# Splitting the expert weights early and storing them in memory, and summing fourth powers of the last batch on TensorE from 32-bit data

## The chip, the cores and the metric

One core of one Trainium2 chip runs the whole program. The metric is the device time of one execution in microseconds (us); the kernel before took 1666.25 us, the median of three runs (1665.62 to 1667.73). Engines are named as in the profile: PE is TensorE, DVE is VectorE, ACT is ScalarE, POOL is GpSimd, SP is SyncE, which here only issues DMAs.

## The reference, cut to what matters

The input has 4 batches. Each becomes 4096 tokens of 256 features: a tokenizer (overlapping patches, a Fourier transform, a matrix), then one layer of attention and one mixture of experts, each behind a layer norm and with a residual.

```python
q = q - mean(q); k = k - mean(k)                      # over the 256 features
k2 = l2_normalize(k*k / (sum(k*k) + 1e-7), axis=tokens)
q2 = l2_normalize(q*q / (sum(q*q) + 1e-7), axis=features)
kv = einsum('bnc,bnd->bcd', k2, v)                    # one 256x256 matrix per batch
attn = v + einsum('bnc,bcd->bnd', q2, kv) / sqrt(N)
h = h + attn @ W_out + b_out
out = tokens + sum over the 2 best of 8 experts of rw[e] * (gelu(tokens @ w1[e] + b1[e]) @ w2[e] + b2[e])
```

The norm of `q2` of one token is the root of the sum of the fourth powers of its 256 queries. Those sums are one part of the change. The other part is the 16 matrices w1[e] and w2[e] (256x256 each, 32-bit in memory), which the kernel uses as pairs of 16-bit matrices: a high part, and a low part that holds what the high part left out.

## The kernel before, in words

The 16384 tokens are 128 tiles of 128 tokens, 32 to a batch (`ALL` = 128, `TILES` = 32). A first long stage works in `STEPS` = 181 steps; in step s every engine does its piece of work for several tiles at once, each at a different point of its way. Which work stands in which step, and in which order, is written out by hand in one loop per engine, and the engines run through these orders independently, held together by semaphores.

- Steps 0 to 127 embed tile s (`embed`, 24 matmuls on PE), ACT copies the result out (`keep_h`, L818), then come layer norm, the transposed tile, the keys and the sum over tokens (`turn`, `keys`, `add_kx`) some steps behind. SP loads the input (`load_x`) and spills each embedded tile to memory (`spill`).
- Forty steps behind (`LEAD` = 40, u = s - 40) the attention of tile u follows: `product_1` and `product_2` on PE, `add_attention` on DVE (L1214 is its first instruction, for tile u - 1), the second layer norm (`normalise_2`, `finish_rows` on ACT, `xn2_low` on DVE, L1233), the transposed row (`turn_2`, `keep_turned`), the router (`route`, `choose`, `ranks`, `place`) and at last `scatter` on POOL (L1532), which writes the finished rows into a list per expert in memory. SP loads the embedded tile back (`load_h`) three steps ahead.
- Queries go by groups of four tiles, G = 0 to 31. `queries` (PE) stands in step 4G + 36, `squares` and `fourth_powers` (ACT, L847, 128x1024 in one instruction) at the end of step 4G + 37. In step 4G + 38 POOL adds the two halves of the fourth powers (`sum_q4`, L1521), ACT copies the sum to a high part (`q4_high`, L854) and POOL subtracts to get a low part (`q4_low`, L1526); for G = 0 alone these two are on DVE (L1178, L1182). In step 4G + 39 `sum_norms` on PE adds over the partitions with eight matmuls, high and low part for each of four tiles, against a column of ones, all of type fp32r (L547, L548). ACT takes the root in step 4G + 40 (`root_norms`), and DVE inverts it.
- In the order of step 4n + 2, DVE does, one behind another: `add_attention`, `xn2_low`, `q2_low` (L1187), `choose` (its last instructions are L1251 and L1254, the one-hot rows `hot`); PE's `ranks` in the next step waits for `hot`, and PE's `sum_norms` stands right behind `ranks`.
- From step 128 on nothing is embedded. The memory on the chip that the embedding used is then given to the experts' weights `w_1` and `w_2`. SP loads them in steps 136 to 143 in eight pieces of two matrices of 128x1024 elements (`load_piece`, into `stage`, which lies in the later output buffer `y_all`); ACT makes the high part in steps 137 to 144 (`weights_high`, L893) behind `fourth_powers` and ahead of the next step's `normalise_2`, and DVE the low part (`weights_low`, L1281) as the last instruction of the same step. `load_piece(j)` waits for the low part of piece j - 3, so SP's later `load_h` wait there too.
- After step 180 the expert stage works through 142 blocks of 256 rows, 71 of every token's first choice and then 71 of the second: `load_block`, `turn_block`, `up`, `gelu`, `split_g`, `down`, and `add_block` (L1545), which writes rows into `out` with an indirect DMA, in the second half adding to what is there. The first block is loaded when the last rows are scattered.

The lines of the helper `three` (L278 to L280) carry most matmuls.

Of the kernel before, what the change touches and what calls it, by code (L numbers as in the profile page):

```python
# [5 lines left out]
F32 = mybir.dt.float32  # L6
# [9 lines left out]
P = 128  # L16
B, C, T, V = 4, 64, 512, 64
D = 256
# [33 lines left out]
LATE_COUNT = STEPS - 4  # L52
YR = 6
SETUP_LOADS = 17
UC = 3
# [4 lines left out]
def build(nc, a, out):  # L60
    ctx = ExitStack()
    with ctx:
# [6 lines left out]
        xs_rows = [nc.dram_tensor(f"xs_rows{x}", (E * CAP, XR // 2), F32, kind="Internal").ap() for x in range(2)]  # L69
        h_rows = nc.dram_tensor("h_rows", (B * NT, D), F32, kind="Internal").ap()  # L70
# [120 lines left out]
        stage = [y_all[:, 4 * D * n:4 * D * n + 4 * D] for n in range(3)]  # L191
# [9 lines left out]
        b2_at = h_b[:].rearrange("p t d -> p (t d)").rearrange("p (j x) -> p j x", j=3)  # L201

# [48 lines left out]
        stage_in = [sem(f"stage_in{n}") for n in range(3)]  # L251
# [40 lines left out]
        def pieces_at(s):  # L292

            return [s] if 0 <= s < 8 else []
# [60 lines left out]
        def _(sp):  # L355
# [42 lines left out]
            def load_piece(j):  # L398
                if j == 0:
                    sp.wait_ge(h_made, ALL)  # L400
                    sp.wait_ge(kx_added, ALL)
                    sp.wait_ge(k4_added, ALL)
                    for n in range(HA):
                        sp.wait_ge(h_spilled[n], 16 * (ALL // HA))
                    sp.dma_start(spare[:], a["c_spare"]).then_inc(spare_in, 16)
                if j >= 3:
                    sp.wait_ge(w_lo_made, j - 2)
                w, e = ("w_1", "w_2")[j % 2], j // 2 * 2
                sp.dma_start(stage[j % 3].rearrange("p (e c d) -> p e c d", e=2, c=DC), a[w][:, e:e + 2])\
                  .then_inc(stage_in[j % 3], 16)  # L410
# [42 lines left out]
            for s in range(STEPS):  # L453
                u = s - LEAD
                if 0 <= s - 1 < ALL:
                    spill(s - 1)
                if s + 8 < ALL:
                    load_x((s + 8) // 4, (s + 8) % 4)
                if s == 2:
                    sp.dma_start(b2_at[:, 0:2, :], a["b_2"].rearrange("p (j e) d -> p j (e d)", j=2)).then_inc(b2_in, 16)  # L460
                if 0 <= u + 3 < ALL:
                    load_h(u + 3)
                for j in pieces_at(s - ALL - 8):
                    load_piece(j)
            for n in SLOTS:
                slot(n)
# [6 lines left out]
        def _(pe):  # L473
# [66 lines left out]
            def sum_norms(G):  # L540
                pe.wait_ge(q4_split, G + 1)
                pe.wait_ge(q2_made, G + 1)
                if G % CHUNKS == 0:
                    pe.wait_ge(m_ready, G // CHUNKS + 1)
                for t in range(4):
                    o = s4_at[:, 2 * t:2 * t + 2]
                    pe.matmul(o, q4_hi[:, t * P:t * P + P], ones_r[:, :], start=True, stop=False)  # L547
                    mm = pe.matmul(o, q4_lo[:, t * P:t * P + P], ones_r[:, :], start=False, stop=True)  # L548
                mm.then_inc(s4_made, 1)
# [125 lines left out]
            def up(n, e):  # L675
                if n == 0:
                    pe.wait_ge(w_lo_made, 8)
                    pe.wait_ge(row2_made, E)
                    pe.wait_ge(xn2T_made, ALL)
                    pe.wait_ge(p2_used, ALL)  # L680
                    pe.wait_ge(p1_used, ALL)
                xT_ready(pe, n)
                if n >= 2:
                    pe.wait_ge(gelu_made, n - 1)
                for f in range(DC):
                    for d in range(DC):
                        w_hi, w_lo = [w_1[:, x, ds(e, 1), d, f * P:f * P + P].rearrange("p o n -> p (o n)")
                                      for x in range(2)]
                        mm = three(pe, half(1 + n % 2, f), w_hi, w_lo, xT[n % UC][:, d, :], xT[n % UC][:, 2 + d, :],
                                   d == 0, d == 1)  # L690
                mm.then_inc(up_made, 1)
# [69 lines left out]
        def _(act):  # L761
# [81 lines left out]
            def fourth_powers(G):  # L843
                act.wait_ge(q2_made, G + 1)
                if G >= 1:
                    act.wait_ge(q4_summed, G)
                act.activation(q4[:].rearrange("p c t -> p (c t)"), q2[:, G % 2].rearrange("p c t -> p (c t)"), ACT.Square)\  # L847
                   .then_inc(q4_made, 1)
# [29 lines left out]
            def finish_rows(t):  # L878
                act.wait_ge(xn2_made, t + 1)
                if t >= RING:  # L880
                    act.wait_ge(rows_stored[t % RING], 32 * (t // RING))
                act.activation(xrow[:, t % RING, 0:D], xn2_32[:, t % 2, :], ACT.Copy).then_inc(xn2_hi_made, 1)
# [7 lines left out]
            def weights_high(j):  # L890
                act.wait_ge(stage_in[j % 3], 16 * (j // 3) + 16)
                w, e = (w_1, w_2)[j % 2], j // 2 * 2
                act.activation(w[:, 0, e:e + 2].rearrange("p e c d -> p (e c d)"), stage[j % 3], ACT.Copy, scale=WS)\  # L893
                   .then_inc(w_hi_made, 1)
# [60 lines left out]
            for s in range(STEPS):  # L955
# [46 lines left out]
                if s % 4 == 2 and 0 <= u + 2 < ALL:  # L1002
                    q4_high((u + 2) // 4)
                for j in pieces_at(s - ALL - 9):
                    weights_high(j)
# [6 lines left out]
        def _(dve):  # L1012
# [265 lines left out]
            def weights_low(j):  # L1278
                w, e = (w_1, w_2)[j % 2], j // 2 * 2
                dve.wait_ge(w_hi_made, j + 1)  # L1280
                dve.scalar_tensor_tensor(out=w[:, 1, e:e + 2].rearrange("p e c d -> p (e c d)"), in0=stage[j % 3], scalar=WS,  # L1281
                                         in1=w[:, 0, e:e + 2].rearrange("p e c d -> p (e c d)"),
# [129 lines left out]
            for s in range(STEPS):  # L1412
# [22 lines left out]
                if s < LEAD and s % 4 == 2 and 0 <= u + 2 < ALL:  # L1435
                    sum_q4((u + 2) // 4)
# [35 lines left out]
                if s < LEAD and s % 4 == 2 and 0 <= u + 2 < ALL:  # L1472
                    q4_low((u + 2) // 4)
# [4 lines left out]
                for j in pieces_at(s - ALL - 9):  # L1478
                    weights_low(j)
# [6 lines left out]
        def _(pool):  # L1486
# [32 lines left out]
            def sum_q4(G):  # L1519
                pool.wait_ge(q4_made, G + 1)  # L1520
                pool.tensor_tensor(q4s[:], q4[:, 0, :], q4[:, 1, :], ALU.add).then_inc(q4_summed, 1)  # L1521

            def q4_low(G):
                pool.wait_ge(q4_summed, G + 1)
                pool.wait_ge(q4_hi_made, G + 1)
                pool.tensor_tensor(q4_lo[:], q4s[:], q4_hi[:].bitcast(F32), ALU.subtract).then_inc(q4_split, 1)  # L1526

# [22 lines left out]
            for s in range(STEPS):  # L1550
# [5 lines left out]
                if s >= LEAD and s % 4 == 2 and 0 <= u + 2 < ALL:  # L1556
                    sum_q4((u + 2) // 4)
                if 0 <= u - 13 < ALL:
                    scatter(u - 13)
                if s >= LEAD and s % 4 == 2 and 0 <= u + 2 < ALL:  # L1560
                    q4_low((u + 2) // 4)
# [76 lines left out]
```

## Time and profile before

| | us |
|---|---|
| median of 3 runs | 1666.25 |
| the profiled execution, its own time | 1665.36 |
| its span, first to last instruction | 1663.5 |

The profiled execution is 0.9 us below the median; 1.9 us of it lie around the span. Windows below are in us from the span's start. The embedding's steps 0 to 127 fill the span until about 905 us, steps 128 to 180 until about 1121 us, the experts the rest. A row of a group of instructions gives line, engine, operation, output and inputs, shape and count, then the busy time and the mean of one in ns, then the idle time of the engine just before them and what ended it. A row of the timeline gives the start and the duration in us.

### The profile page before, as it was taken

To read this page: it belongs to the slowest core of one execution; us is meant where nothing else is said; L and a number is where in the kernel's file an instruction comes from. 1 tells how busy PE (TensorE), PEld (TensorE's weight loads), DVE (VectorE), ACT (ScalarE), POOL (GpSimd) and SP (SyncE) were. 2 spreads that over 40 slices of the span, in tenths; PEclk is the share of its full clock that TensorE was granted. 3 is DMA by queue.
4 is the path that set the end of the run, shared out by engine and by line. 5 is a ranking of instruction groups with operands and counts; after the bars stand their busy time and mean duration, and the time that the engine had idled before them with its cause. 6 is when DMAs were issued, how large, how long until landed. Compare 5 with 4: busy or idle time off the path is not lost. (4 is left out here: it accounts for less than half of the span.)

```text
span 1663.5 us, 45029 instructions
## 1 busy us (share of the span) xinstructions
PE 1495.9 (90%) x13509; PEld 1319.9 (79%) x13509; DVE 1198.9 (72%) x3952; ACT 1093.8 (66%) x2698; POOL 850.2 (51%) x782
## 2 busy tenths in 40 slices
PE   7999999999999999999997767717899999999984
PEld 6899988988889889889895556606799998877773
DVE  6466657787787888788877887745888886555552
ACT  1577767777777778677776555516788884544442
POOL 0175112243533545335454555562566577888887
PEclk9999999999999999999998777758999999999998
DMA  3433322233333333333221432245455557888886
GB/s 110 152 99 95 103 71 91 80 117 106 120 106 108 123 104 121 104 111 124 93 82 61 151 109 81 71 151 158 139 161 165 164 161 149 143 145 138 139 142 86
DMA packets 143207, 196.91 MB, mean 118 GB/s; under 512 B 19392, under 2 KB 111936, under 8 KB 142720
## 3 DMA queue, kind: packets, MB, share of 16 engines
q1 hardware_dynamic: 103424, 122.71, 25.5%
q0 software_dynamic: 39552, 71.34, 18.6%
q8 instruction: 119, 1.95, 0.5%
q14 instruction: 112, 0.92, 0.2%
HBM read 101.10 MB, written 92.87 MB: 117 GB/s over the span
## 5 line engine op out<-in xcount | busy, mean ns | idle before, releaser
L1545 POOL DMA_INDIRECT out<-y_all,row_at x284 | 380.4, 1339 | 159.5 <-issue 77.0
L1532 POOL DMA_INDIRECT xs_rows<-xrow,slot_u x256 | 255.1, 996 | 255.7 <-DVE slot_u L1276 181.5
L278 PE MATMUL bank<-w_tok,x_hi 128*128 128x256 f32 x1024 | 303.7, 297 | 5.5 <-DVEq L268 3.2
L279 PE MATMUL bank<-w_tok,x_lo 128*128 128x256 f32 x1024 | 290.6, 284 | 0.0
L280 PE MATMUL bank<-w_tok,x_hi 128*128 128x256 f32 x1024 | 290.4, 284 | 0.0
L1500 POOL TENSOR_TENSOR k4acc<-k4acc,k 128x256 f32<-128x256 f32 x124 | 95.2, 768 | 305.9 <-ACT k L803 302.2
L902 ACT ACTIVATE g_all<-bank,col 128x256 f32<-128x256 f32 x284 | 119.2, 470 | 132.8 <-PE bank L280 132.7
L278 PEld LDWEIGHTS bank<-w_tok,x_hi 128*128 128x128 f32 x1024 | 197.0, 192 | 9.7 <-issue 4.5
L279 PEld LDWEIGHTS bank<-w_tok,x_lo 128*128 128x128 f32 x1024 | 197.4, 193 | 0.6
L280 PEld LDWEIGHTS bank<-w_tok,x_hi 128*128 128x128 f32 x1024 | 196.9, 192 | 0.0
L278 PE MATMUL bank<-xT_all,w 128*128 128x256 f16 x568 | 156.6, 276 | 15.1 <-issue 12.6
L278 PE MATMUL bank<-w,g_hi_all 128*128 x568 | 155.3, 273 | 7.9 <-DVE g_lo_all L1364 7.9
L279 PE MATMUL bank<-xT_all,w 128*128 128x256 f16 x568 | 156.6, 276 | 0.0
L280 PE MATMUL bank<-xT_all,w 128*128 128x256 f16 x568 | 156.2, 275 | 0.0
L280 PE MATMUL bank<-w,g_hi_all 128*128 x568 | 155.3, 273 | 0.0
L279 PE MATMUL bank<-w,g_lo_all 128*128 x568 | 155.3, 273 | 0.0
L668 PE MATMUL bank<-ident,xg_all 128*128 128x128 f16 x1136 | 88.2, 221 | 37.0 <-DMA xg_all<-xs_rows 36.5
L1150 DVE BATCH_NORM_STATS2 st<-h_a 128x6 f32<-128x256 f32 x128 | 54.3, 424 | 90.0 <-ACT h_a L818 89.6
L888 ACT ACTIVATE xn2T<-bank 128x512 f16<-128x512 f16 x128 | 75.9, 593 | 61.6 <-PE bank L583 61.5
L788 ACT ACTIVATE xn<-h_a,norm_by,rstd 128x255 f32<-128x255 f32 x128 | 76.2, 596 | 59.2 <-DVE norm_by L1124 59.2
L668 PEld LDWEIGHTS bank<-ident,xg_all 128*128 128x128 f16 x1136 | 74.7, 99 | 45.8 <-issue 39.5
L818 ACT ACTIVATE h_a<-bank 128x256 f32<-128x256 f32 x128 | 47.8, 373 | 96.2 <-PE bank L280 91.2
(220 smaller groups left out, 4799.4 us busy)
## 6 DMA issues: line engine op xcount, KB each, us to landing
xg_all<-xs_rows SPq DMA_DIRECT2D x142, 260.0 KB
x_raw<-x_in SPq DMA_DIRECT2D x128, 288.0 KB, 2.9
h_rows<-h_a SPq DMA_DIRECT2D x128, 128.0 KB, 1.7
h_b<-h_rows SPq DMA_DIRECT2D x128, 128.0 KB, 2.7
xs_rows<-xnT SPq DMA_DIRECT2D x18, 260.0 KB, 3.0
out<-y_all,row_at POOLq DMA_INDIRECT x284
xs_rows<-xrow,slot_u POOLq DMA_INDIRECT x256, 2.7
y_all<-w_in SPq DMA_DIRECT2D x8, 512.0 KB, 4.6
```

What stands on the lines that cost most here:

```text
L278: eng.matmul(o, hi, w_hi, start=first, stop=False, skip_group_check=free)
L279: eng.matmul(o, lo, w_hi, start=False, stop=False, skip_group_check=free)
L280: return eng.matmul(o, hi, w_lo, start=False, stop=last, skip_group_check=free)
L668: mm = pe.transpose(o[:, x * BLOCK + hh * P:x * BLOCK + hh * P + P], xg[n % UC][:, hh, x * P:x * P + P], ident16[:, :])
L788: act.activation(xn32[:, t % 2, 0:D - 1], h_a[:, t % HA, 0:D - 1], ACT.Identity, scale=rstd[:, t % 4:t % 4 + 1], bias=norm_by[:, t % 4:t % ...
L818: act.activation(h_a[:, g % HA, :], half(0, 0), ACT.Copy).then_inc(h_kept, 1)
L888: act.activation(xn2T[:, t % TR, :], half(0, 1).bitcast(F16), ACT.Copy).then_inc(xn2T_made, 1)
L902: ins = act.activation(g32[n % UC][:, f * BLOCK:f * BLOCK + BLOCK], half(1 + n % 2, f), ACT.Gelu, scale=1.0 / WS, bias=col_1[:, ds(e, 1), ...
L1150: dve.bn_stats(st[:, g % 4, :], h_a[:, g % HA, :])
L1500: pool.tensor_tensor(k4acc[:, p, :], k4acc[:, p, :], k4[:, t % 2, :], ALU.add).then_inc(k4_added, 1)
L1532: pool.indirect_dma_start(xs_rows[x], bass.IndirectOffsetOnAxis(slot_u[:, t // 4 % 2, t % 4, x:x + 1], 0), xrow[:, t % RING, :].bitcast(F3 ...
L1545: pool.indirect_dma_start(out, bass.IndirectOffsetOnAxis(row_at[:, r, hh:hh + 1], 0), y[r][:, hh * D:hh * D + D], None, compute_op=ALU.add ...
```

## The change: what it does, and the diff

It has two parts.

- **Weights.** The 16 matrices are loaded one at a time (128x512 elements, 256 KB) in the odd steps 1 to 31, split by ACT and DVE in the even steps 4 to 34, and stored by SP as 16-bit high and low parts into a new buffer in memory, `w16`, in the odd steps 5 to 35. The pieces stand in `xrow`, a buffer that is first needed by `finish_rows` in step 45, which now waits for the last store. In step 136 SP issues two DMAs of 2 MB each that bring all high and low parts to `w_1` and `w_2`. The expert stage waits for these (`w_in`) instead of for the eighth low part.
- **Fourth powers.** `sum_q4` and `q4_low` leave POOL. For groups G = 0 to 22 they are now all on DVE, at the places where only G = 0 was. For G = 23 to 31 (`LATE_NORMS` = 23, steps 129 and later) they are gone together with `q4_high`: PE's `sum_norms` reads the fourth powers themselves, of type fp32 and not fp32r, in eight matmuls of the two halves of each tile against 32-bit ones. `fourth_powers` of the next group then waits for these matmuls.

```diff
+LATE_NORMS = (ALL - LEAD) // 4 + 1
+PIECES = 16
+        w16 = [nc.dram_tensor(f"w16_{x}", (P, 2, E, DC * D), F16, kind="Internal").ap() for x in range(2)]
...
+        pieces = xrow[:].rearrange("p t d -> p (t d)")
+        stage = [pieces[:, 1024 * n:1024 * n + 1024].bitcast(F32) for n in range(2)]
...
         def pieces_at(s):
-            return [s] if 0 <= s < 8 else []
+            return [s // 2] if s % 2 == 0 and 0 <= s < 2 * PIECES else []
...
             def load_piece(j):
-                if j == 0:
-                    sp.wait_ge(h_made, ALL)
...
-                if j >= 3:
-                    sp.wait_ge(w_lo_made, j - 2)
+                if j >= 2:
+                    sp.wait_ge(w_hi_made, j - 1)
+                    sp.wait_ge(w_lo_made, j - 1)
+                e = j // 2
+                sp.dma_start(stage[j % 2].rearrange("p (c d) -> p c d", c=DC), a[("w_1", "w_2")[j % 2]][:, e])\
+                  .then_inc(stage_in[j % 2], 16)
+            def store_piece(j):
+                e = j // 2
+                sp.wait_ge(w_hi_made, j + 1)
+                sp.wait_ge(w_lo_made, j + 1)
+                for x, part in enumerate((piece_hi[j % 2], piece_lo[j % 2])):
+                    sp.dma_start(w16[j % 2][:, x, e, :], part).then_inc(w_stored[j % 2], 16)
+            def load_weights():
+                sp.wait_ge(h_made, ALL)
+                sp.wait_ge(kx_added, ALL)
+                sp.wait_ge(k4_added, ALL)
+                for n in range(HA):
+                    sp.wait_ge(h_spilled[n], 16 * (ALL // HA))
+                for n in range(2):
+                    sp.wait_ge(w_stored[n], 16 * PIECES)
+                sp.dma_start(spare[:], a["c_spare"]).then_inc(spare_in, 16)
+                for o, i in ((w_1, w16[0]), (w_2, w16[1])):
+                    sp.dma_start(o[:].rearrange("p x e c d -> p (x e c d)"), i.rearrange("p x e n -> p (x e n)")).then_inc(w_in, 16)
...
-                for j in pieces_at(s - ALL - 8):
+                for j in pieces_at(s - 1):
                     load_piece(j)
+                for j in pieces_at(s - 5):
+                    store_piece(j)
+                if s == ALL + 8:
+                    load_weights()
...
             def sum_norms(G):
-                pe.wait_ge(q4_split, G + 1)
+                if G >= LATE_NORMS:
+                    pe.wait_ge(q4_made, G + 1)
+                else:
+                    pe.wait_ge(q4_split, G + 1)
...
+                    if G >= LATE_NORMS:
+                        for c in range(DC):
+                            mm = pe.matmul(o, q4[:, c, t * P:t * P + P], ones32[:, :], start=c == 0, stop=c == DC - 1)
+                        continue
...
-                    pe.wait_ge(w_lo_made, 8)
+                    pe.wait_ge(w_in, 32)
...
             def fourth_powers(G):
-                    act.wait_ge(q4_summed, G)
+                    act.wait_ge(q4_summed, min(G, LATE_NORMS))
+                if G > LATE_NORMS:
+                    act.wait_ge(s4_made, G)
...
             def weights_high(j):
-                act.activation(w[:, 0, e:e + 2].rearrange("p e c d -> p (e c d)"), stage[j % 3], ACT.Copy, scale=WS)\
-                   .then_inc(w_hi_made, 1)
+                act.activation(piece_hi[j % 2], stage[j % 2], ACT.Copy, scale=WS).then_inc(w_hi_made, 1)
...
-                if s % 4 == 2 and 0 <= u + 2 < ALL:
+                if s % 4 == 2 and 0 <= (u + 2) // 4 < LATE_NORMS:
                     q4_high((u + 2) // 4)
-                for j in pieces_at(s - ALL - 9):
+                for j in pieces_at(s - 4):
                     weights_high(j)
...
-                if s < LEAD and s % 4 == 2 and 0 <= u + 2 < ALL:
+                if s % 4 == 2 and 0 <= (u + 2) // 4 < LATE_NORMS:
                     sum_q4((u + 2) // 4)
...
-                if s < LEAD and s % 4 == 2 and 0 <= u + 2 < ALL:
+                if s % 4 == 2 and 0 <= (u + 2) // 4 < LATE_NORMS:
                     q4_low((u + 2) // 4)
-                for j in pieces_at(s - ALL - 9):
+                for j in pieces_at(s - 4):
                     weights_low(j)
...
-                if s >= LEAD and s % 4 == 2 and 0 <= u + 2 < ALL:
-                    sum_q4((u + 2) // 4)
                 if 0 <= u - 13 < ALL:
                     scatter(u - 13)
-                if s >= LEAD and s % 4 == 2 and 0 <= u + 2 < ALL:
-                    q4_low((u + 2) // 4)
```

## Rows read from the trace of the kernel before

**Rows 1.** The page's head and slices: span, granted clock, bytes moved, 40 slices of 41.6 us.

```profile
span 1663.5 us, 45029 instructions
PEclk9999999999999999999998777758999999999998
GB/s 110 152 99 95 103 71 91 80 117 106 120 106 108 123 104 121 104 111 124 93 82 61 151 109 81 71 151 158 139 161 165 164 161 149 143 145 138 139 142 86
```

**Rows 2.** Windows: length; busy of PE, PEld, DVE, ACT, POOL; PEclk, DMA share, GB/s.

```profile
300.00:880.00 580.00, 568.85 (x5197) 509.15 (x5194) 472.27 (x1743) 446.13 (x1157) 256.72 (x270) 1.00 0.34 108
885.00:1088.00 203.00, 149.48 (x1185) 116.58 (x1183) 156.04 (x574) 115.67 (x251) 107.75 (x103) 0.78 0.30 95
```

**Rows 3.** Timeline of POOL: the first and the last of the 24 scatters at the stage's end.

```profile
1088.70 0.97 POOL L1532 DMA_INDIRECT xs_rows<-xrow,slot_u  x1 [2.58 <-DVE slot_u L1276]
...
1118.83 0.97 POOL L1532 DMA_INDIRECT xs_rows<-xrow,slot_u  x1 [0.30 <-issue]
```

**Rows 4.** The chain that ended last, in order of time, at two places.

```profile
1137.11 2.81 DMA xg_all<-xs_rows
...
1440.84 7.14 DMA out<-y_all,row_at x2
```

**Rows 5.** Timeline of DVE, `add_attention`, in steps 137, 138, 142, 146 and 162.

```profile
931.51 0.48 DVE L1214 SCALAR_TENSOR_TENSOR att<-bank,r_q,h_b 128x256 f32<-128x256 f32 x1
...
940.54 0.47 DVE L1214 SCALAR_TENSOR_TENSOR att<-bank,r_q,h_b 128x256 f32<-128x256 f32 x1
...
963.91 0.47 DVE L1214 SCALAR_TENSOR_TENSOR att<-bank,r_q,h_b 128x256 f32<-128x256 f32 x1
...
982.14 0.48 DVE L1214 SCALAR_TENSOR_TENSOR att<-bank,r_q,h_b 128x256 f32<-128x256 f32 x1
...
1057.39 0.48 DVE L1214 SCALAR_TENSOR_TENSOR att<-bank,r_q,h_b 128x256 f32<-128x256 f32 x1
```

**Rows 6.** Groups of DVE, 885 to 1090 us.

```profile
L1233 DVE TENSOR_TENSOR xrow<-xn,xrow 128x256 f16<-128x256 f32 x42 | 23.2, 552 | 9.6 <-ACT xrow L882 9.6
L1187 DVE TENSOR_TENSOR q_lo<-q,q_hi 128x256 fp32r<-128x256 f32 x38 | 20.0, 527 | 0.0
L1281 DVE SCALAR_TENSOR_TENSOR w<-y_all,w 128x1024 f16<-128x1024 f32 x8 | 12.9, 1610 | 4.7 <-ACT w L893 4.7
L1251 DVE TENSOR_SCALAR ids_f<-ids_f 128x4 f32<-128x4 f32 x11 | 8.5, 768 | 0.8
L1254 DVE TENSOR_TENSOR hot<-iota_e,e_now 128x64 f16<-128x64 f32 x10 | 4.6, 464 | 0.7
```

**Rows 7.** Groups of ACT, 885 to 1090 us.

```profile
L893 ACT ACTIVATE w<-y_all 128x1024 f16<-128x1024 f32 x8 | 8.3, 1043 | 0.0
```

**Rows 8.** Groups of POOL, 885 to 1090 us.

```profile
L1521 POOL TENSOR_TENSOR q4s<-q 128x512 f32<-128x512 f32 x9 | 11.7, 1299 | 1.6 <-ACT q L847 1.4
```

**Rows 9.** Groups of DVE, 300 to 880 us.

```profile
L1254 DVE TENSOR_TENSOR hot<-iota_e,e_now 128x64 f16<-128x64 f32 x20 | 4.5, 225 | 1.5
L1251 DVE TENSOR_SCALAR ids_f<-ids_f 128x4 f32<-128x4 f32 x20 | 3.4, 170 | 1.5
```

**Rows 10.** Timeline of DVE: the two shapes undisturbed.

```profile
1067.45 0.41 DVE L1233 TENSOR_TENSOR xrow<-xn,xrow 128x256 f16<-128x256 f32 x1
1067.78 0.41 DVE L1187 TENSOR_TENSOR q_lo<-q,q_hi 128x256 fp32r<-128x256 f32 x1
```

**Rows 11.** Timeline of PE: the first and the last of eight matmuls of `sum_norms`.

```profile
1028.30 0.25 PE L547 MATMUL bank<-ones_r,q_hi 128*128 128x2 f32 x1
...
1029.08 0.25 PE L548 MATMUL bank<-ones_r,q_lo 128*128 128x2 f32 x1
```

**Rows 12.** Timeline of PE: two 32-bit matmuls against 32-bit ones, in `sum_k4`.

```profile
917.78 0.56 PE L639 MATMUL bank<-ones,k4acc 128*128 128x2 f32 x4
```

**Rows 13.** Groups of ACT, 60 to 200 us.

```profile
L818 ACT ACTIVATE h_a<-bank 128x256 f32<-128x256 f32 x32 | 12.2, 381 | 16.6 <-PE bank L280 16.6
```

**Rows 14.** Groups of DVE, 60 to 290 us.

```profile
L1178 DVE TENSOR_TENSOR q4s<-q 128x512 f32<-128x512 f32 x1 | 0.7, 684 | 0.0
```

More of the change, by code:

```diff
@@ L190, in build @@
         y = [y_all[:, 2 * D * n:2 * D * n + 2 * D] for n in range(YR)]
-        stage = [y_all[:, 4 * D * n:4 * D * n + 4 * D] for n in range(3)]
         g32 = [g32_all[:, n, :] for n in range(UC)]
@@ L201, in build @@
         b2_at = h_b[:].rearrange("p t d -> p (t d)").rearrange("p (j x) -> p j x", j=3)
+        pieces = xrow[:].rearrange("p t d -> p (t d)")
+        stage = [pieces[:, 1024 * n:1024 * n + 1024].bitcast(F32) for n in range(2)]
+        piece_hi, piece_lo = [[pieces[:, 2048 + 1024 * n + 512 * x:2560 + 1024 * n + 512 * x] for n in range(2)] for x in range(2)]
         def tail(rows, x, dt=F32):
@@ L250, in build @@
         ranks_read = sem("ranks_read")
-        stage_in = [sem(f"stage_in{n}") for n in range(3)]
+        stage_in = [sem(f"stage_in{n}") for n in range(2)]
+        w_stored, w_in = [sem(f"w_stored{n}") for n in range(2)], sem("w_in")
         b2_in, row2_made = sem("b2_in"), sem("row2_made")
@@ L398, in load_piece @@
             def load_piece(j):
-                if j == 0:
-                    sp.wait_ge(h_made, ALL)
[L401 to L405, printed above, removed]
-                if j >= 3:
-                    sp.wait_ge(w_lo_made, j - 2)
-                w, e = ("w_1", "w_2")[j % 2], j // 2 * 2
-                sp.dma_start(stage[j % 3].rearrange("p (e c d) -> p e c d", e=2, c=DC), a[w][:, e:e + 2])\
-                  .then_inc(stage_in[j % 3], 16)
+                if j >= 2:
[21 more added lines that the diff above has]
+                    sp.dma_start(o[:].rearrange("p x e c d -> p (x e c d)"), i.rearrange("p x e n -> p (x e n)")).then_inc(w_in, 16)
             def tiles_landed(ring, each, first, last):
@@ L879, in finish_rows @@
                 act.wait_ge(xn2_made, t + 1)
+                if t == 0:
+                    for n in range(2):
+                        act.wait_ge(w_stored[n], 16 * PIECES)
                 if t >= RING:
@@ L890, in weights_high @@
             def weights_high(j):
-                act.wait_ge(stage_in[j % 3], 16 * (j // 3) + 16)
-                w, e = (w_1, w_2)[j % 2], j // 2 * 2
-                act.activation(w[:, 0, e:e + 2].rearrange("p e c d -> p (e c d)"), stage[j % 3], ACT.Copy, scale=WS)\
-                   .then_inc(w_hi_made, 1)
+                act.wait_ge(stage_in[j % 2], 16 * (j // 2) + 16)
+                if j >= 2:
+                    act.wait_ge(w_stored[j % 2], 32 * (j // 2))
+                act.activation(piece_hi[j % 2], stage[j % 2], ACT.Copy, scale=WS).then_inc(w_hi_made, 1)
             def gelu(n):
@@ L1278, in weights_low @@
             def weights_low(j):
-                w, e = (w_1, w_2)[j % 2], j // 2 * 2
                 dve.wait_ge(w_hi_made, j + 1)
-                dve.scalar_tensor_tensor(out=w[:, 1, e:e + 2].rearrange("p e c d -> p (e c d)"), in0=stage[j % 3], scalar=WS,
-                                         in1=w[:, 0, e:e + 2].rearrange("p e c d -> p (e c d)"),
+                dve.scalar_tensor_tensor(out=piece_lo[j % 2], in0=stage[j % 2], scalar=WS, in1=piece_hi[j % 2],
                                          op0=ALU.mult, op1=ALU.subtract).then_inc(w_lo_made, 1)
@@ L1517, in bias_down @@
                 pool.drain().then_inc(row2_made, 1)
[L1519 to L1526, printed above, removed]
             def scatter(t):
```

## The prediction, made before the change was built

> **What bounds the kernel now.** I began with the page's head and its slices [rows 1]: the span is 1663.5 us, and the granted clock of TensorE is full except in the slices around 900 to 1165 us, which are the steps after the last embedding. The windows say why to look there [rows 2]. From 300 to 880 us TensorE is busy 568.9 of 580 us at full clock: the embedding is its work, and what other engines do is hidden unless it keeps TensorE waiting. From 885 to 1088 us it is busy only 149.5 of 203 us although its clock is 0.78, VectorE 156.0, ScalarE 115.7: no engine is full, and the time is a chain that goes from one to another. A mean of 0.78 over the two levels 2.4 and 1.2 GHz is 56% of the stretch at the upper one and 44% at the lower.
>
> That stretch ends in 24 scatters on GpSimd one behind another, from 1088.7 to 1119.8 us [rows 3], 1.3 us each (0.97 busy, 0.30 between); GpSimd waited for VectorE before the first of them. The first block of the experts is loaded when the last of them has landed [rows 4], and at the end the chain is a row of scatters into `out`. Nothing in the change touches what lies behind 1088 us, so I count a microsecond won before it as one at the end. The steps there go by `add_attention` [rows 5]: from step 146 to 162 they take 75.3 us, 4.7 a step, 18.8 a group of four. With the weights' pieces in them, steps 138 to 142 take 23.4 and steps 142 to 146 take 18.2, and step 137 to 138 alone 9.0.
>
> **The change part by part.** All sums are against the profiled execution, 1665.4 us, which is 0.9 below the median.
>
> *The weights leave steps 137 to 144.* Eight instructions of 1.04 us go from ScalarE and eight of 1.61 us, with 4.7 us of waits, from VectorE [rows 6, 7]. What they cost is read from the steps. One piece stands in the steps before 138: 9.0 against 4.7 for a mean step, 4.3. Four stand between 138 and 142: 23.4 against 18.8, 4.6. Three stand between 142 and 146: 18.2 against 18.8, -0.6. Together **8.3 us**. The bounds: 4.6, if step 137 is long for another reason (the batch's matrix is made just before), and 17.6, all of VectorE's busy time and waits; the pieces in ScalarE lie in the same steps. On SP nine DMAs and the waits for the low parts leave, three DMAs come in step 136. They are 4.2 MB in one go, and at 165 GB/s, the best slice [rows 1], that is 25 us, in which the `load_h` behind them in SP's queue are late. A tile is loaded in step s for use in step s + 4, 19 us later, and SP runs ahead where nothing stops it: 0, with 6 us as the other end. The experts need the weights some 200 us later.
>
> *The pieces in the embedding.* Sixteen times ScalarE gets half of 1.04 us [rows 7] and VectorE some 0.68 us, by the only undisturbed instruction on 128x512 32-bit elements [rows 14]. ScalarE waits 16.6 us in 32 tiles for TensorE before it copies a tile out, 0.52 us a tile [rows 13], just what a piece takes in every second step. So most is covered. If that cover is gone, `keep_h` is late and the next `embed` with it. SP issues 16 loads and 32 stores more; `store_piece` waits for the low part, and behind it in SP's order stand the next spill and input that is needed three steps later: 0. Bounds 0 and 16 x 1.2 = 19 us. The new wait in `finish_rows` (step 45) is for stores issued by step 35: 0.
>
> *Fourth powers of groups 1 to 22* go from GpSimd to VectorE: two instructions of 0.68 us a group, 30 us in all if nothing hid them. VectorE has 108 us idle in the 580 of the embedding [rows 2], and loses the stalls that the next part describes. For this and the pieces I take **2 us lost**, near the lower end because TensorE has the row of the bound and the others the slack; the other end is 49.
>
> *Fourth powers of the last nine groups.* GpSimd's two instructions take 1.3 us each [rows 8], and where they run VectorE's are stretched: the row `ids_f` takes 768 ns in the mean of 11 here, 170 in the embedding; `hot` 464 against 225 [rows 6, 9]; `xrow` 552 and `q_lo` 527 against 410 undisturbed [rows 6, 10]. That is 11 x 0.60 = 6.6, 10 x 0.24 = 2.4, 42 x 0.14 = 6.0 and 38 x 0.12 = 4.4, together 19.4 us or 2.2 a group. They stand in the steps in which TensorE waits for `hot`, on the chain. The 0.62 us of `q4_high` on ScalarE are not counted; VectorE's `choose` lies beside them.
>
> Against it `sum_norms` gets dearer. Two 32-bit matmuls against 32-bit ones are four records in 0.56 us [rows 12], so eight are 16 instead of the eight of fp32r [rows 11], whose distance is 0.11 us (0.78 over seven) at full clock, and 0.22 at half. Nine groups bring 72 records more: 8.0 us at full clock, 16.0 at half, 11.5 at 56% to 44%. Behind `hot` VectorE has a path of its own to the next queries, so of TensorE's 11.5 I put half on the chain, 5.7; ends 0 and 16.0. The Trainium skill (FP8 and Floating Point Precision, TensorE Precision Notes) states four passes through the array for true 32-bit data; the rows show two records a matmul, and by four the 72 would be 216 and the price three times as high. Net gain by the rows: 19.4 - 5.7 = **13.7 us**; ends 19.4 - 16.0 = 3.4 and 19.4, and more if the clock rises (below).
>
> **Sum:** 8.3 + 13.7 - 2.0 = 20.0 us, 1645.4 for the profiled execution, and with 0.9 for the median **1646 us**.
>
> **The rivals.**
> *TensorE takes the stalls' place.* All records on the chain at half clock: 8.3 + 3.4 - 2.0 = 9.7, so 1657. For it: the clock is low in 44% of the stretch, and `ranks` and `sum_norms` stand ahead of TensorE's products of the next step. Against: it idles 53 of 203 us.
> *The clock comes back.* TensorE fell to half speed in this stretch and not in the embedding, where it had no gaps [rows 2]. If the shorter gaps keep it up, its 149.5 us of work become 117, 33 less. With half of that on the chain: 8.3 + (19.4 - 4.0) + 16 - 2 = 38, so 1629. Against: one wait for ScalarE per group, behind `squares` and `fourth_powers`, is left as it is.
> *The rows of h come late* behind the two large DMAs, 6 us: 1652.
> *The embedding pays (slower).* The pieces and the sums are put into the stage in which TensorE is full. Each piece is a chain over ScalarE and VectorE of 1.2 us ahead of `keep_h` and of the low part that `keys` wait for, and each sum 1.4 us ahead of the same. With half of the 49 us uncovered, 25 are lost against 22 won: 1669. It decides from 22 us on, 0.2 us of each of the embedding's 128 steps. Against: rows 13, and VectorE's idle time.
> *The 32-bit sums take four slots (slower).* If a matmul held TensorE for four slots of 0.16 us, 72 matmuls would cost 46 us where 11.5 are paid now, 35 more: 8.3 + 19.4 - 35 - 2 = -9, so 1675; it decides from 26 us on, over three slots a matmul. Rows 12 speak against it. The Trainium skill's four passes (the same page and section) are this case.
> That the change doesn't do what it says I don't count: no instruction is left in steps 137 to 144, and what waits for `w_in` waits long after 25 us.
>
> **How the numbers follow.** My forecast 0.50, TensorE's path 0.17, the clock 0.13, late rows 0.08, the embedding 0.08, four slots 0.04. About 0.2% (3.3 us) is what a measurement of this kernel can tell from no change. The first four are faster, 0.88, of which I give 0.03 to no change since their lower bounds (4.6 for the weights, 3.4 for the sums) add up to little; some of the two slower ones end there too: faster 0.85, same 0.05, slower 0.10. The range runs from the value of the risen clock, 1629, half of whose chance lies below, to 1663, past TensorE's path with the weights at their lower bound; outside are 0.06 and the 0.12 of the slower cases.
>
> **What would show it.** In the changed profile the step from 137 to 138 should be near 4.7 us and steps 138 to 142 near 17; `ids_f` should be at 0.17 us throughout; `sum_norms` 144 records in groups 23 to 31, 0.11 or 0.22 apart; the first of the last 24 scatters about 20 us earlier, and the end by as much; TensorE's busy time from 300 to 880 us unchanged, the last embedding no more than 2 to 3 us later. I am wrong if the embedding ends later by more, if `sum_norms` is longer than 1.8 us at full clock, if VectorE waits for h rows in steps 140 to 144, or if a group still takes 18.8 us because another wait ends last.

## The result, and the profile after

The changed kernel takes 1624.86 us, the median of four runs (1620.88 to 1628.66), against 1665.93 of the kernel before: a ratio of 0.975 (95% interval 0.973 to 0.978), **41 us less**. The prediction was 1646, 20 us less, so the direction was right and the predicted gain was half of what came. The profiled execution is the longest of the four, 1628.66.

The page's head and clock slices after the change; the low stretch is still there, shorter and higher than in [rows 1]:

```profile
span 1626.8 us, 45210 instructions
PEclk9999999999999999999999898758999999999997
```

Windows of the kernel after: the embedding, and steps 128 to 168 (length; busy of PE, PEld, DVE, ACT, POOL; PEclk, DMA share, GB/s):

```profile
300.00:880.00 580.00, 571.28 (x5232) 514.17 (x5230) 475.86 (x1807) 450.58 (x1172) 215.03 (x232) 0.99 0.35 108
868.60:1039.90 171.30, 144.56 (x1272) 116.96 (x1272) 126.72 (x573) 105.48 (x242) 80.93 (x85) 0.88 0.34 112
```

The same steps of the kernel before:

```profile
876.60:1081.50 204.90, 155.66 (x1200) 121.09 (x1200) 158.55 (x582) 118.14 (x259) 107.10 (x103) 0.78 0.29 93
```

By `add_attention` step 128 starts at 876.6 us in the kernel before, not at about 905. These steps are 33.6 us shorter, and they start 8.0 us earlier (868.6 against 876.6). TensorE does 72 records more and is busy 11 us less; VectorE is busy 32 us less; GpSimd lost 18 instructions and 26 us. The timeline of POOL, first and last of the 24 scatters, and of DVE, `add_attention` in steps 137, 138, 142, 146 and 162, answer to [rows 3, 5]:

```profile
1046.79 0.96 POOL L1557 DMA_INDIRECT xs_rows<-xrow,slot_u  x1 [2.91 <-DVE slot_u L1312]
...
1076.71 0.96 POOL L1557 DMA_INDIRECT xs_rows<-xrow,slot_u  x1 [0.30 <-issue]
```

```profile
919.08 0.48 DVE L1250 SCALAR_TENSOR_TENSOR att<-bank,r_q,h_b 128x256 f32<-128x256 f32 x1
922.59 0.47 DVE L1250 SCALAR_TENSOR_TENSOR att<-bank,r_q,h_b 128x256 f32<-128x256 f32 x1
...
938.51 0.48 DVE L1250 SCALAR_TENSOR_TENSOR att<-bank,r_q,h_b 128x256 f32<-128x256 f32 x1
...
954.25 0.48 DVE L1250 SCALAR_TENSOR_TENSOR att<-bank,r_q,h_b 128x256 f32<-128x256 f32 x1
...
1017.58 0.48 DVE L1250 SCALAR_TENSOR_TENSOR att<-bank,r_q,h_b 128x256 f32<-128x256 f32 x1 [0.28 <-PE bank L287]
```

The first scatter is 41.9 us earlier than in [rows 3] and the last 42.1. Step 137 to 138 takes 3.5 us where it took 9.0 (but step 136 to 137 takes 6.9 where it took 4.4; see the rivals below), steps 138 to 142 take 15.9 (23.4), 142 to 146 15.7 (18.2), and a group in steps 146 to 162 15.8 (18.8). The span is only 36.6 us shorter: behind step 168 this execution takes 586.9 us and that of before 582.0, where the profiles of the experiments below lie between 579.8 and 585.6 with the same code. I count that as scatter of the expert stage, which no run here separates.

Groups of DVE, 885 to 1050 us, answer to [rows 6]; the timeline of PE shows one group's sums [rows 12]:

```profile
L1269 DVE TENSOR_TENSOR xrow<-xn,xrow 128x256 f16<-128x256 f32 x43 | 18.3, 425 | 13.5 <-ACT xrow L918 13.5
...
L1223 DVE TENSOR_TENSOR q_lo<-q,q_hi 128x256 fp32r<-128x256 f32 x37 | 15.5, 420 | 0.0
...
L1287 DVE TENSOR_SCALAR ids_f<-ids_f 128x4 f32<-128x4 f32 x11 | 2.6, 233 | 0.8
...
L1290 DVE TENSOR_TENSOR hot<-iota_e,e_now 128x64 f16<-128x64 f32 x11 | 2.5, 225 | 0.8
```

```profile
929.95 1.92 PE L576 MATMUL bank<-ones,q 128*128 128x2 f32 x16
```

Three of the four stretched rows are back at their undisturbed values, as predicted, and `ids_f` nearly (233 ns in the mean for 170). In this group 16 records take the 1.9 us that 0.11 apart make, just above the 1.8 that the prediction had set as a sign of being wrong; they are two records a matmul all the same. So the mechanisms happened; their sizes have to be found.

### The profile page after: what moved, and what is told of

It is laid out like the page before. It is cut to its first block and busy times, and to the rows that moved or that the text cites. A ratio compares the mean times of both kernels' runs of the same rounds, so it can differ in the third digit from the quotient of the medians.

```text
span 1626.8 us, 45210 instructions
## 1 busy us (share of the span) xinstructions
PE 1486.4 (91%) x13581; PEld 1315.4 (81%) x13581; DVE 1176.0 (72%) x4004; ACT 1088.9 (67%) x2697; POOL 770.4 (47%) x720
## 5 line engine op out<-in xcount | busy, mean ns | idle before, releaser
L1570 POOL DMA_INDIRECT out<-y_all,row_at x284 | 374.2, 1318 | 171.3 <-DVE y_all L1424 80.7
L1398 DVE TENSOR_TENSOR g_lo_all<-g_all,g_hi_all 128x512 f16<-128x512 f32 x142 | 98.6, 694 | 10.9 <-issue 0.4
```

Source lines behind the costliest of these rows:

```text
L1398: dve.tensor_tensor(g_lo[s], g32[s], g_hi[s], ALU.subtract).then_inc(g_split, 1)
L1570: pool.indirect_dma_start(out, bass.IndirectOffsetOnAxis(row_at[:, r, hh:hh + 1], 0), y[r][:, hh * D:hh * D + D], None, compute_op=ALU.add ...
```

## The experiments

Times of stages come from the `add_attention` rows of each kernel's one profile. "To hot" is the time from `add_attention` of a step 4n + 2 to the start of `hot` (L1254, after L1290), "from hot" the rest of the group; both are means of the five groups from step 146 on. The clock is that of steps 128 to 168. The kernel before was run again beside each group of experiments, so the time that a run is compared with differs a little.

| kernel | steps 41-128 | 128-146 | 146-166 | to hot | from hot | clock |
|---|---|---|---|---|---|---|
| before | 641.8 | 105.6 | 93.2 | 7.7 | 11.0 | 0.78 |
| after | 634.5 | 85.7 | 79.2 | 5.7 | 10.1 | 0.88 |
| after_again | 635.9 | 84.1 | 77.3 | 5.6 | 9.9 | 0.92 |
| weights_alone | 641.1 | 94.8 | 90.0 | 8.2 | 9.8 | 0.82 |
| sums_alone | 635.0 | 94.6 | 77.3 | 5.6 | 9.9 | 0.88 |
| pool_beside | 636.0 | 97.3 | 95.0 | 8.2 | 10.8 | 0.83 |
| before_warm | 641.7 | 105.8 | 92.0 | 8.3 | 10.1 | 0.88 |
| early_on_pool | 641.2 | 84.0 | 78.6 | 5.8 | 9.9 | 0.91 |
| late_on_dve | 635.9 | 85.0 | 80.1 | 5.8 | 10.2 | 0.92 |
| norms_twice | 635.9 | 98.0 | 97.2 | 6.2 | 13.2 | 0.81 |
| norms_first | 635.9 | 85.5 | 76.2 | 5.7 | 9.6 | 0.93 |
| warm | 635.9 | 85.6 | 78.6 | 5.8 | 9.9 | 0.93 |
| early32 | 646.9 | 84.0 | 78.6 | 5.8 | 9.9 | 0.92 |

**weights_alone.** The second part of the change taken back:

```diff
-                if G >= LATE_NORMS:
-                    pe.wait_ge(q4_made, G + 1)
-                else:
-                    pe.wait_ge(q4_split, G + 1)
+                pe.wait_ge(q4_split, G + 1)
...
+                if s >= LEAD and s % 4 == 2 and 0 <= u + 2 < ALL:
+                    sum_q4((u + 2) // 4)
                 if 0 <= u - 13 < ALL:
                     scatter(u - 13)
+                if s >= LEAD and s % 4 == 2 and 0 <= u + 2 < ALL:
+                    q4_low((u + 2) // 4)
```

> The changed kernel with the fourth powers as before the change; the weights' part stands alone. Theory A (parts add; from the two traces steps 128 to 146 gain 19.9 us, of which four groups at 2.5 us belong to the fourth powers): 10 us less than before, 1656, embedding unchanged. Rival B (the prediction's term): 8.3 less, 1 lost in the embedding, 1658 to 1659. Rival C (the two parts help each other through the granted clock): 5 or less, 1661.

Measured: 1653.84 against 1667.97, ratio 0.992 (0.990 to 0.995), 14 us less. Steps 136 to 146 take 44.0 us instead of 55.0, and the embedding is as long as before: the sixteen pieces there cost nothing. Theory A is nearest, with 3 us more in steps 146 to 166 that no theory had.

**sums_alone.** The kernel before with the second part alone: the diff of weights_alone, read the other way and put on the kernel before.

> The kernel before with the fourth powers' part alone; the weights' pieces stay in steps 137 to 144. Theory A: the embedding's steps 41 to 128 gain 7 us and the last nine groups 2.5 us each, 30 us less, 1636. Rival B (the prediction's terms, 13.7 won and 1 lost): 1653. Rival C (the gain of the late groups is mostly that the two parts together keep the clock up): 1645.

Measured: 1633.96 against 1667.97, ratio 0.982 (0.979 to 0.984), 34 us less. The embedding is 6.8 us shorter, steps 128 to 168 are 26.9 us shorter (204.9 to 178.0) with the weights still in them. Theory A; the prediction's 13.7 and its loss in the embedding fall, and Rival C too.

**pool_beside.** The changed kernel with two additions a late group on GpSimd that nobody waits for:

```diff
+            def beside(G, n):
+                pool.wait_ge(q4_made, G + 1)
+                pool.wait_ge(q4_split, LATE_NORMS)
+                pool.wait_ge(q4_summed, 2 * G - LATE_NORMS + n)
+                pool.tensor_tensor(q4s[:], q4_hi[:].bitcast(F32), q4_lo[:].bitcast(F32), ALU.add).then_inc(q4_summed, 1)
...
+                late = s % 4 == 2 and LATE_NORMS <= (u + 2) // 4 < ALL // 4
+                if late:
+                    beside((u + 2) // 4, 0)
                 if 0 <= u - 13 < ALL:
                     scatter(u - 13)
+                if late:
+                    beside((u + 2) // 4, 1)
```

> The changed kernel in which GpSimd adds two 128x512 32-bit buffers twice in each of groups 23 to 31, at the places of the old sums; no instruction waits for the results. Theory A (the late groups' gain is VectorE rid of GpSimd's stretches): ids_f back at about 0.77 us in the late steps and the 22 us of the late groups lost, 1645 to 1648. Rival B (the gain is that sum_norms no longer waits for GpSimd's chain of three instructions over two engines): VectorE's rows stretched, the time 1625 to 1630. Middle: the rows' own excess and no more, 19 us, 1644.

Measured: 1658.69 against 1667.97, ratio 0.995 (0.994 to 0.997): of the 41 us, only 9 are left. Steps 128 to 168 take 198.8 us, 27 to 31 more than the two profiles of the changed kernel (171.3 and 167.8). The timelines of POOL and DVE in steps 154 to 156:

```profile
1010.75 1.28 POOL L1557 TENSOR_TENSOR q4s<-q_hi,q_lo 128x512 f32<-128x512 f32 x1
...
1014.47 1.28 POOL L1557 TENSOR_TENSOR q4s<-q_hi,q_lo 128x512 f32<-128x512 f32 x1
```

```profile
1010.88 1.45 DVE L1269 TENSOR_TENSOR xrow<-xn,xrow 128x256 f16<-128x256 f32 x1 [1.34 <-ACT xrow L918]
...
1014.00 1.79 DVE L1287 TENSOR_SCALAR ids_f<-ids_f 128x4 f32<-128x4 f32 x1
```

`xrow` takes 1.45 us for 0.41 and `ids_f` 1.79 for 0.17. They end 0.30 and 0.04 us after GpSimd's instruction (1012.03, 1015.75), and `ids_f` is held although it starts 0.47 us ahead of it. Theory A, and the price is above it: steps 146 to 166 are even longer than in the kernel before (95.0 for 93.2). The sixteen records stay there: the nine sums take 22.4 us in this kernel, 13.6 in the kernel before. No result of GpSimd is waited for, so the wait of `sum_norms` for GpSimd is not needed to explain the loss.

**before_warm.** The kernel before with idle work for TensorE:

```diff
+            def keep_busy(n):
+                for _ in range(n):
+                    pe.matmul(half(1, 1), ident16[:, :], w_k[:, 0, 0, :], start=True, stop=True)
...
+                if s >= ALL + 8 and s % 4 == 2 and 0 <= u - 10 < ALL:
+                    keep_busy(6)
...
+                if s >= ALL + 8 and s % 4 == 3 and 0 <= u - 11 < ALL:
+                    keep_busy(6)
```

> The kernel before, in which TensorE does six more 128x256 16-bit matmuls ahead of route and six ahead of ranks in each group from step 136 on, into a bank nobody reads, where it would wait. Theory A (the low clock of steps 128 to 168, 89 us at half, lengthens the chain): half-clock time under 50 us there and 10 to 20 us less, 1646 to 1656. Rival B (the clock is a result of waits, and TensorE is not on the chain): the clock rises and the time stays at 1664 to 1668. Rival C: the added matmuls stand on the chain, 0.5 us at each of 20 places, 1671 to 1676.

Measured: 1666.86 against 1667.97, ratio 0.999 (0.998 to 1.001), the same. Windows, steps 146 to 166 of before and of before_warm:

```profile
982.10:1075.40 93.30, 72.79 (x582) 56.77 (x583) 70.01 (x272) 51.05 (x112) 52.12 (x50) 0.77 0.24 79
```

```profile
982.70:1074.70 92.00, 69.60 (x643) 51.98 (x643) 72.19 (x272) 51.70 (x112) 51.91 (x50) 0.93 0.25 81
```

The granted clock rises from 0.77 to 0.93, and 20 steps get 1.3 us shorter. Rival B: in the kernel before the clock is nearly beside the chain. Whether the added matmuls cost some of what the clock gave was not separated.

**after_again.** The changed kernel, unchanged.

> The changed kernel itself, so that the other kernels of this group stand beside it on the same chip. All theories: within 0.3% of 1624.9, 1620 to 1630.

Measured: 1623.64 against 1666.36, ratio 0.973 (0.970 to 0.976).

**early_on_pool.** In the changed kernel GpSimd has the sums of groups 1 to 22 as before:

```diff
-                if s % 4 == 2 and 0 <= (u + 2) // 4 < LATE_NORMS:
+                if s < LEAD and s % 4 == 2 and 0 <= u + 2 < ALL:
                     sum_q4((u + 2) // 4)
...
+                if s >= LEAD and s % 4 == 2 and 0 <= (u + 2) // 4 < LATE_NORMS:
+                    sum_q4((u + 2) // 4)
                 if 0 <= u - 13 < ALL:
                     scatter(u - 13)
+                if s >= LEAD and s % 4 == 2 and 0 <= (u + 2) // 4 < LATE_NORMS:
+                    q4_low((u + 2) // 4)
```

> The changed kernel with the fourth powers of groups 1 to 22 on GpSimd as before; the late groups keep the 32-bit sums. Theory A (GpSimd's two instructions make VectorE late in the embedding too, and TensorE waits for it 0.36 us in one step of each group): steps 41 to 128 take 641 to 642 us again, 7 us lost, 1632. Rival B (the prediction: GpSimd's work is hidden there and VectorE's costs 2): 2 us won, 1623.

Measured: 1629.50 against 1666.36, ratio 0.977 (0.974 to 0.980), 5.9 us above after_again; steps 41 to 128 take 641.2 us. Theory A. The step in which it is lost, by two `keep_h` of ACT (steps 91 and 92), in the kernel before:

```profile
604.05 0.36 ACT L818 ACTIVATE h_a<-bank 128x256 f32<-128x256 f32 x1
...
613.20 0.36 ACT L818 ACTIVATE h_a<-bank 128x256 f32<-128x256 f32 x1
```

and in sums_alone:

```profile
598.53 0.36 ACT L826 ACTIVATE h_a<-bank 128x256 f32<-128x256 f32 x1
...
607.33 0.36 ACT L826 ACTIVATE h_a<-bank 128x256 f32<-128x256 f32 x1
```

These are 9.15 us and 8.80, 0.35 us in one step of each group, and no row of PE between them shows idle time. The rows of VectorE and the starts on PE tell where it goes. In the kernel before GpSimd's `q4_low` runs from 603.46 to 604.75 us, and its next addition to 605.42; VectorE's `k_lo` is held until then, and TensorE's first matmul with the next `xnT` starts 0.24 us after the one ahead of it:

```profile
604.08 1.63 DVE L1139 SCALAR_TENSOR_TENSOR k_lo<-k,k_scale,k_hi 128x256 f16<-128x256 f32 x1
...
610.84 0.19 PE L624 MATMUL bank<-before,ones 128*128 128x64 f16 x1
611.08 0.27 PE L278 MATMUL bank<-w_k,xnT 128*128 128x256 f16 x1
```

In sums_alone `k_lo` is shorter by 0.70 us, and the same matmul starts 0.03 us after the one ahead:

```profile
598.91 0.93 DVE L1149 SCALAR_TENSOR_TENSOR k_lo<-k,k_scale,k_hi 128x256 f16<-128x256 f32 x1
...
605.19 0.19 PE L632 MATMUL bank<-before,ones 128*128 128x64 f16 x1
605.22 0.27 PE L279 MATMUL bank<-w_k,xnT 128*128 128x256 f16 x1
```

That is 0.21 us. The first matmul with `xn_hi` behind `k_lo` adds 0.16 (0.28 us after the one ahead, for 0.12); the two make the 0.35. `sum_norms` itself does not wait in either kernel.

**late_on_dve.** One constant: no group takes the 32-bit way, VectorE sums all.

```diff
-LATE_NORMS = (ALL - LEAD) // 4 + 1
+LATE_NORMS = ALL // 4
```

> The changed kernel with the late groups' sums done as the early ones: two VectorE instructions of 0.68 us and one copy on ScalarE a group, and eight fp32r matmuls in place of the sixteen records. Theory A (VectorE is the chain of the late groups, so 1.4 us on it cost about that much, 9 x 1.0 to 9 x 1.4): 9 to 13 us lost, 1634 to 1638. Rival B (only GpSimd's absence counts, where the sum is made does not): 1623 to 1627. Rival C (the saved eight records were on the chain): 1620.

Measured: 1626.07 against 1666.36, ratio 0.974 (0.971 to 0.978), 2.4 us above after_again with overlapping intervals. Rival B: 1.4 us more on VectorE and eight records fewer on TensorE a group are nearly an even trade. What matters is that GpSimd is out.

**norms_twice.** TensorE makes each late 32-bit sum twice:

```diff
-                        for c in range(DC):
+                        for c in list(range(DC)) * 2:
                             mm = pe.matmul(o, q4[:, c, t * P:t * P + P], ones32[:, :], start=c == 0, stop=c == DC - 1)
```

> The changed kernel with each 32-bit sum of groups 23 to 31 made twice: 144 more records at 0.11 to 0.22 us, 16 to 32 us of TensorE. Theory A (behind hot the chain of the late groups runs over VectorE and ScalarE; TensorE's sums are beside it): 0 to 5 us lost, 1625 to 1630. Rival B (the prediction's half on the chain): 10 to 12 us lost, 1635 to 1637. Rival C (all on the chain): 20 or more, 1645.

Measured: 1655.98 against 1666.36, ratio 0.994 (0.991 to 0.996), 32 us above after_again. Rival C: the loss is 0.22 us for each of 144 records. The rows of the nine sums grow by less, from 17.7 us in after_again to 39.0, 21 of the 32. The other 11 go with a lower clock, 0.81 for 0.92; the two were not separated. The window of steps 146 to 166 has TensorE nearly full at a low clock:

```profile
968.40:1065.50 97.10, 87.31 (x703) 72.34 (x703) 58.65 (x271) 49.61 (x109) 38.77 (x40) 0.77 0.25 77
```

```profile
1014.97 3.71 PE L576 MATMUL bank<-ones,q 128*128 128x2 f32 x32
```

Twice the records take 3.7 us in this group for 1.9. Sixteen more a group stand on the chain, then. The eight that the change itself added seem hardly to: from hot, weights_alone with eight fp32r records takes 9.8 us and the changed kernel with sixteen 9.9 to 10.1. No run adds the eight and nothing else; weights_alone has GpSimd's sums too.

**norms_first.** TensorE makes the late sums ahead of `ranks`:

```diff
+                early = s >= ALL and s % 4 == 3 and 0 <= u + 1 < ALL
+                if early:
+                    sum_norms((u + 1) // 4)
                 if s >= ALL and s % 4 == 3 and 0 <= u - 11 < ALL:
                     ranks((u - 11) // 4)
...
-                if s % 4 == 3 and 0 <= u + 1 < ALL:
+                if not early and s % 4 == 3 and 0 <= u + 1 < ALL:
                     sum_norms((u + 1) // 4)
```

> The changed kernel in which TensorE makes the late groups' sums ahead of ranks, where it waits 0.7 us for hot, and not behind. Theory A (the 1.9 us of the sums stand on the chain between hot and the next group, as making them twice cost 32 us): from hot to the next group's add_attention under 9.3 us instead of 9.9 to 10.1, 5 to 8 us less in nine groups, 1616 to 1619. Rival B (ranks come 1.2 us later and hold VectorE or the queries by as much): 1622 to 1627.

Measured: 1625.87 against 1664.86, ratio 0.976 (0.974 to 0.978). From hot is 9.6 us, 0.3 to 0.5 less; the time is the same within the runs' scatter. That is Rival B's time; where the gain is given back no row was found to show.

**warm.** The changed kernel with `keep_busy(6)` ahead of `route` and `keep_busy(3)` ahead of `ranks`, as in before_warm.

> The changed kernel in which TensorE does six more 128x256 16-bit matmuls ahead of route and three ahead of ranks in each group from step 136 on, into a bank nobody reads. Theory A (with GpSimd gone TensorE is on the chain, so the clock now counts): granted clock over 0.95 from step 128 to 168, 3 to 5 us less, 1619 to 1621. Rival B (as in the kernel before, the clock rises and the time stays): 1622 to 1626.

Measured: 1623.84 against 1664.86, ratio 0.975 (0.973 to 0.977). That is Rival B's time, but the test says little: the clock of steps 128 to 168 is 0.93, not over 0.95, and after_again had 0.92 without the added matmuls.

**early32.**

```diff
-LATE_NORMS = (ALL - LEAD) // 4 + 1
+LATE_NORMS = 1
```

> The changed kernel with the 32-bit sums in groups 1 to 22 as well, so without VectorE's two instructions and ScalarE's copy there. Theory A (TensorE is full in the embedding, each of 22 groups gets eight records at 0.11 us more): 19 us lost in steps 41 to 128, 1643. Rival B (VectorE's 1.4 us less a group end the waits that TensorE still has there, up to 0.35 us a step): 8 to 12 us lost, 1634.

Measured: 1634.82 against 1664.86, ratio 0.981 (0.979 to 0.983), some 11 us above after_again; steps 41 to 128 take 11.0 us more. Rival B. From one `keep_h` to the next, in the mean of the embedding, the step with the records is 0.94 us longer than in the changed kernel and two others of the group are 0.19 and 0.18 shorter: over 22 groups 21 us of records, of which VectorE's smaller load gives some 8 back.

## Why the prediction was right or wrong

**Weights, 8.3 us: mis-sized.** Alone they bring 11.0 us in steps 136 to 146. Piece by piece: steps 136 to 138 went from 13.4 us to 7.9, 138 to 142 from 23.4 to 17.7, 142 to 146 from 18.2 to 18.4. The step that failed is the comparison with a mean step of 4.7: the steps around the weights are shorter than that when they hold no pieces. The other 3 us, in steps 146 to 166, where no piece stood, I can't explain. With the sums already off GpSimd they don't come (77.3 us in sums_alone, 79.2 and 77.3 in the changed kernel; 9 to 10 us in the medians for the weights), so they go with GpSimd's sums, but how was not tried. The clock of these steps rose too, from 0.77 to 0.84, but before_warm, at 0.93, won only 1.3 us. `load_h` late was right at 0: steps 138 to 146 show no wait for rows of h.

**Embedding, 2 us lost: wrong in sign.** The pieces are free (641.1 against 641.8), as taken. The sums of groups 1 to 22 win 5.3 to 6.8 us instead of costing. The prediction put them into VectorE's idle time, and took TensorE's 568.9 busy us of 580 [rows 2] as a sign that the other engines had slack. That is the step that failed: one step in four was 0.35 us longer while GpSimd summed, because GpSimd held VectorE and VectorE made TensorE late, and some 20 groups of 0.35 make 7 us. The last `keep_h` comes 7.3 us earlier (862.9 for 870.2; 4.8 in after_again), where I had allowed for 2 to 3 later. In the kernel before VectorE's rows of the embedding looked undisturbed [rows 9] because I had picked two that stand elsewhere there; `k_lo` is one that is held. The rival "the embedding pays" falls with this; early32 shows what would have made it true: eight records more a group on the full TensorE cost 11 us.

**Fourth powers of the last nine groups, 19.4 us of stalls: the term that failed most.** Pool_beside puts it at 27 to 31. The mechanism was right, and so was the sum as a sum: measured against the median of the same form in the changed kernel, VectorE's rows of steps 128 to 168 are stretched by some 22 us in the kernel before, 25 in weights_alone and pool_beside and 3 in the changed kernel. The step that failed took these 19 us for the price. Steps 128 to 168 became 27 us shorter in sums_alone, where 19 us of stretch went, and pool_beside pays 27 to 31 for 22; only on top of the weights was it about one to one (22 us of stretch, 20 to 23 of time). Look at two groups of the kernel before, POOL, then DVE, then PE (steps 154 and 150):

```profile
1026.39 1.28 POOL L1526 TENSOR_TENSOR q_lo<-q4s,q_hi 128x512 fp32r<-128x512 f32 x1
...
1008.55 1.27 POOL L1526 TENSOR_TENSOR q_lo<-q4s,q_hi 128x512 fp32r<-128x512 f32 x1
```

```profile
1025.90 1.82 DVE L1251 TENSOR_SCALAR ids_f<-ids_f 128x4 f32<-128x4 f32 x1
...
1006.36 0.17 DVE L1251 TENSOR_SCALAR ids_f<-ids_f 128x4 f32<-128x4 f32 x1
...
1008.36 1.76 DVE L1233 TENSOR_TENSOR xrow<-xn,xrow 128x256 f16<-128x256 f32 x1
```

```profile
1009.88 0.37 PE L547 MATMUL bank<-ones_r,q_hi 128*128 128x2 f32 x1 [2.59 <-POOL q_lo L1526]
```

In the first, `ids_f` waits for the whole of GpSimd's `q4_low`, and `hot` comes 8.1 us after `add_attention`. In the second `ids_f` is free and `hot` comes at 5.7, but then TensorE waits 2.59 us for `q4_low` itself, `xrow` is held for 1.76, and the rest of the group takes 13.1 us. Either way the group pays, and the sum over VectorE's rows has no place for TensorE's wait of the second kind. By halves, from the kernel before to sums_alone: to hot 7.7 to 5.6, 2.1 a group, from hot 11.0 to 9.9, 1.1 a group; 3.2 times nine is an estimate of 29. The Trainium skill (SBUF — State Buffer, "Who interferes with whom") says that a VectorE instruction with two SBUF inputs contends with a GpSimd instruction that reads SBUF, that one in a two-port mode contends with GpSimd too, and that whoever issues first has the shared ports for its whole instruction while the other fully blocks. The trace agrees that a row is held whole: the two held rows above end 0.05 and 0.30 us after GpSimd's. It does not show the first one winning: `ids_f` of step 154 starts 0.49 us ahead of GpSimd's row and is held 1.65 us beyond its 0.17 all the same. So GpSimd's 2.6 us a group, by that rule an estimate of 23 us in nine, bound nothing here.

**Records of `sum_norms`, 5.7 us: probably too dear.** 16 records take 1.92 us at full clock, as worked out, but the 11.5 us of which I took half did not come. The nine sums take 13.6 us in the kernel before, where five of them run at half clock (1.84 us and more each), and 18.7 and 17.7 in the two profiles of the changed kernel, where most run at full clock: 4 to 5 us more. From hot the eight more seem to cost 0.1 to 0.3 us of a group, an estimate of 1 to 3 us in nine that no run shows by itself. Norms_twice shows that the next sixteen have a price. Net of stalls and records: 13.7 predicted, 27 measured (sums_alone), 20 to 23 on top of the weights (weights_alone to the changed kernel).

**The rivals.** "The clock comes back" gave 1629, close to the result, by luck: the clock did rise, 0.78 to 0.88 and 0.92, but raised by itself in the kernel before it gave 1.3 us in the steps where it went from 0.77 to 0.93 (before_warm). After the change it was hardly raised by itself (warm), so what it is worth there stays open, but it is not nothing. From step 136 to 137 TensorE is busy the whole time in both profiles of the changed kernel, and the lower clock takes longer; warm has 4.6 us there, at 1.00:

```profile
912.13:919.08 6.95, 6.95 (x34) 5.46 (x34) 3.28 (x18) 1.57 (x5) 0.00 (x0) 0.52 0.92 326
```

```profile
915.21:920.30 5.09, 5.09 (x34) 3.86 (x34) 3.18 (x17) 1.57 (x5) 0.00 (x0) 0.74 0.95 336
```

"TensorE takes the stalls' place" did not happen as a whole, though norms_twice shows how near it stands. "Four slots" falls by the 1.92 us: two records a matmul. The Trainium skill (FP8 and Floating Point Precision, TensorE Precision Notes) states four passes through the array for true 32-bit data. The rows show two records a matmul; how many passes a record holds they do not tell.

**The sum as it came:** 6 to 7 us in the embedding, 34 to 37 us in steps 128 to 168 (204.9 to 171.3 and 167.8); the two parts alone, 14 and 34, make 48 and together 41 to 43, so they share 5 to 7.

## What to carry to other kernels

A stall between two engines is priced by the chain that it moves, and not by the mean stretch of the rows in which it is seen: look at single groups, and where a row escaped, look for who waited instead. Work that "nobody waits for" on an engine that blocks another has to be counted as work of the blocked one, in stages that look full as well. A low granted clock next to idle time was here a sign of a chain elsewhere, as a few idle matmuls showed; where TensorE is busy all the time, as in step 136, the same clock is time.

## What the runs showed that I had not expected

- An instruction of VectorE on 128x4 elements takes 1.8 us instead of 0.17, if a GpSimd instruction of 1.3 us stands beside it, and ends with it. Not every one is held: beside the sum from 1004.82 to 1006.10 us of the kernel before the index search runs at its usual 0.16, and the 128x4 subtraction behind it takes 0.88 us:

```profile
1005.16 0.16 DVE L1245 FIND_INDEX8 top_i<-top,bank 128x8 uint32<-128x8 f32 x1
1005.24 0.88 DVE L1247 TENSOR_TENSOR xrow<-top 128x4 f32<-128x4 f32 x1
```

- TensorE lost 0.35 us in one step of four in a stage in which it has only 11 idle us of 580, and 9 after the change: waits of 0.16 and 0.21 us between overlapping matmuls were not in its idle time.
- In steps 146 to 166 TensorE is busier in norms_twice than in any other kernel here, 87.3 of 97.1 us, and is granted 0.77, while before_warm, 69.6 of 92.0 us busy, is granted 0.93. The reason was not looked for.
